# The last additions of a graph network kernel, shared between VectorE and GpSimd

## What was changed

VectorE takes both last low halves of chunk 4 one after the other, ahead of its additions, and then finishes the tiles 10 to 24 only. GpSimd waits for `wsel` and then handles the chunks 0 and 1, each with two instructions of 125 x 1280 elements: `y * wsel` in place, where `wsel` is a column for each tile, broadcast over its 256 elements, and then the addition to `acc`. The stores go out in the order 2, 3, 0, 1, 4, out of an unrolled loop.

```diff
+POOLED = 2
...
-        with sp.Fori(0, NC) as i:
-            sp.wait_ge(sem("final_done"), i * G + G)
+        for c in (2, 3, 0, 1, 4):
+            if c < POOLED:
+                sp.wait_ge(sem("pool_finished"), c + 1)
+            else:
+                sp.wait_ge(sem("final_done"), (c - POOLED) * G + G)
             for lo, hi in PARTS_OF_ROWS:
-                sp.dma_start(od[lo:hi, bass.ds(i * G, G), :], accv[lo:hi, bass.ds(i * G, G), :]).then_inc(
+                sp.dma_start(od[lo:hi, c * G:(c + 1) * G, :], accv[lo:hi, c * G:(c + 1) * G, :]).then_inc(
                     sem("stored"), 16)
...
+        pool.wait_ge(sem("wsel_ready"), 1)
+        for c in range(POOLED):
+            pool.wait_ge(sem("yffn_evac"), c * G + G)
+            chunk, y = accv[:, c * G:(c + 1) * G, :], x_rows[:, c * G:(c + 1) * G, :]
+            done.did(pool.tensor_tensor(y, y, free(wsel, c * G, [[1, G], [0, D]]), ALU.mult))
+            done.settle()
+            pool.tensor_tensor(chunk, chunk, y, ALU.add).then_inc(sem("pool_finished"), 1)
...
-        done.did(dve.tensor_tensor(wsel, pref, wv, ALU.mult))
-        done.settle()
+        dve.tensor_tensor(wsel, pref, wv, ALU.mult).then_inc(sem("wsel_ready"), 1)
+        take_low(NC - 1, 6)
+        take_low(NC - 1, 7)
+        dve.wait_ge(sem("wsel_ready"), 1)
         dve.wait_ge(sem("xn2_added"), NC)
-        for m in (6, 7):
-            take_low(NC - 1, m)
-            for t in range((m - 6) * 2 * G, (m - 5) * 2 * G):
-                finish(t)
+        for t in range(POOLED * G, T - G):
+            finish(t)
         for t in range(T - G, T):
             take_y(t)
             finish(t)
```

## What the kernel has to compute

```python
x = x + gnn(xn, edge_index, ...) + mix(xn[None], ...)[0]
x = x + ffn(_layernorm(x, axis=-1)[None], ...)[0]

# ffn
weights = (einsum('bsd,do->bso', x, wr) + br)[..., 0]
_, idx = top_k(weights, k)               # sel_idx = idx[:, :k - 1]
h = gelu(einsum('bkd,dh->bkh', sel, w1) + b1)
y = (einsum('bkh,hd->bkd', h, w2) + b2) * w_sel[..., None]
processed = zeros_like(x).at[batch_idx, sel_idx].set(y)
return processed + x
```

## Where the time went without the edit

| | |
|---|---|
| median of 3 runs | 1969.75 us (1967.97 to 1970.26) |
| the profiled execution | 1971.26 us, its span 1969.4 us |
| busy in the span: TensorE, VectorE, ScalarE, GpSimd | 1326.1, 838.1, 499.3, 534.0 us |
| VectorE and GpSimd busy, 1950 to 1956 us | 5.90 and 0.00 us |
| VectorE and GpSimd busy, 1956 to 1962 us | 5.93 and 0.00 us |
| the 16 DMA engines' share, 1950 to 1956, 1956 to 1962 and 1962 to 1970 us | 0.20, 0.93, 0.49 |

### Profiler output for the unedited kernel

The page is one execution under the profiler, slowest core; times in us unless marked ns, Lnnn a source line. Parts: engine busy times, 40 slices in busy tenths (PEclk is TensorE's granted clock), DMA queues, the critical chain, the costliest instruction groups (busy, mean ns, idle before and its releaser), DMA issues.

```text
span 1969.4 us, 20167 instructions
## 1 busy us (share of the span) xinstructions
PE 1326.1 (67%) x7097; PEld 881.0 (45%) x7097; DVE 838.1 (43%) x1503; ACT 499.3 (25%) x922; POOL 534.0 (27%) x537
## 2 busy tenths in 40 slices
PE   3950111201211178886999999999999998896896
PEld 1530011000100045554566666666666665564775
DVE  6760000000000067777455555532222227887785
ACT  3040000000101045541222222213222221233882
POOL 1187777666676600000000000000000009303200
PEclk9975555555555589997999999999999999998998
DMA  8810000000000000003322222221222214441002
GB/s 254 268 59 0 0 1 0 0 0 1 0 0 0 0 1 1 0 1 87 89 58 71 58 64 66 55 84 50 62 63 63 63 51 125 111 111 32 1 1 66
DMA packets 46191, 99.51 MB, mean 51 GB/s; under 512 B 19078, under 2 KB 31251, under 8 KB 46001
## 3 DMA queue, kind: packets, MB, share of 16 engines
q1 hardware_dynamic: 32814, 98.55, 17.6%
q0 software_dynamic: 13312, 0.13, 0.5%
HBM read 75.79 MB, written 22.85 MB: 50 GB/s over the span
## 4 chain that ended last, share of the span: by engine, by line
PE 46%; DVE 17%; another core or an unknown queue 15%; issue 15%; ACT 4%; DMA 1%; POOL 1%; SPq 0%; DVEq 0%; ACTq 0%; POOLq 0%
PE psum L1592 44%; DVE scr L1152 3%; DVE scr L897 2%; PE psum L1896 1%; DVE scr L1110 1%; POOL acc L550 1%; DVE big L783 1%; DVE scr L1103 1%; DVE big L1087 1%; DVE scr L1114 1%; DVE scr L1100 1%; DVE scr L1097 1%; DMA rows<-in_x 1%; DVE acc L1169 1%
## 5 line engine op out<-in xcount | busy, mean ns | idle before, releaser
L529 POOL DMA_INDIRECT counts<-big,eidx x416 | 426.3, 1025 | 249.0 <-issue 167.6
L1592 PE MATMUL psum<-big,wm 128*128 128x313 f32 x312 | 105.5, 494 | 271.4 <-issue 159.1
L1592 PE MATMUL psum<-rows,scr 125*125 125x512 f16 x1250 | 278.3, 381 | 11.6 <-DVE scr L1100 9.4
L1592 PE MATMUL psum<-big,scr 125*125 125x512 f16 x1250 | 278.5, 379 | 1.0 <-DVE big L1004 1.0
L1592 PEld LDWEIGHTS psum<-rows,scr 125*125 125x125 f16 x1250 | 170.2, 137 | 113.6 <-DVE scr L1100 10.2
L1592 PEld LDWEIGHTS psum<-big,scr 125*125 125x125 f16 x1250 | 169.7, 136 | 95.4 <-DVE big L1004 1.5
L1592 PEld LDWEIGHTS psum<-big,wm 128*128 128x128 f32 x312 | 66.9, 220 | 309.2 <-issue 174.3
L545 POOL MEMSET big<- 128x4 f16 x1 | 0.1, 115 | 696.0 <-PE psum L1592 696.0
L1592 PE MATMUL psum<-wb,scr 128*125 128x512 f16 x600 | 137.5, 379 | 1.4 <-DVE scr L987 1.4
L1592 PEld LDWEIGHTS psum<-wb,scr 128*125 128x125 f16 x600 | 80.9, 136 | 46.0 <-DVE scr L987 1.9
L1592 PE MATMUL psum<-wb,big 128*125 128x256 f16 x600 | 76.3, 282 | 23.8 <-DVE big L1163 21.1
(11 more groups left out here) (360 smaller groups left out, 2059.1 us busy)
## 6 DMA issues: line engine op xcount, KB each, us to landing
scr<-counts SPq DMA_DIRECT2D x75, 683.6 KB
counts<-wb SPq DMA_DIRECT2D x25, 683.6 KB
counts<-big,eidx POOLq DMA_INDIRECT x416
scr<-counts SPq DMA_DIRECT2D x75, 79.3 KB
scr<-in_x SPq DMA_DIRECT2D x25, 125.0 KB
rows<-in_x SPq DMA_DIRECT2D x5, 560.0 KB
out<-acc SPq DMA_DIRECT2D x5, 560.0 KB
wb<-in_w SPq DMA_DIRECT2D x1, 2048.0 KB
```

The lines of the kernel that those rows point to most:

```text
L529: pool.indirect_dma_start(cells, bass.IndirectOffsetOnAxis(ap=eidx[:, r * EQ + g:r * EQ + g + 1], axis=0), evalue[:, at_c:at_c + 1], None, ...
L1592: return pe.matmul(o, l, r, start=start, stop=stop)
```

## Timing with the edit

Run time stayed within half a per cent, up by 0.36%.

The changed kernel takes 1975.92 us, the median of 42 runs (1971.06 to 1994.61), against 1969.85 us before (42 runs, 1960.88 to 1982.34). The ratio is 1.0036, with a 95% interval of 1.0026 to 1.0046: slower by about 6 us. The ratio lies a little above that of the medians, 1.0031; the set holds three executions of 1992.84 to 1994.61 us, where that of before has none above 1982.34.

The account below looks back on a forecast made before the run. VectorE was taken to bound the end: 1950.8 + 10.1 + GpSimd's 11.8 gives 1972.7, with the 4.5 us tail 1977.2, and with the stores 1979. Predicted: 1978.5 us, range 1974 to 1981.5.

Parts of the forecast that it names:

- The main cause: Last stretch: VectorE's two-tensor instructions stand still while GpSimd's run, so 10.1 us and 11.8 us of work add up.
- The stores: End of kernel: first store waits for chunk 2, near 1966; five chunks take 11.2 us, giving 1979 instead of 1977.2.
- the serial sum: Last stretch: 1950.8 + 10.1 (VectorE) + 11.8 (GpSimd) gives 1972.7 us for the later engine, 1977.2 with the tail.
- The rival in the prediction: Last stretch: the broadcast multiplication doesn't hold VectorE up, only adds do; about 1972 us; within 0.2% had chance 0.13.
- A large gain: Whole kernel: a gain of over 0.2% was called hardly possible even if nothing excluded anything; faster had chance 0.02.
- the case without exclusion: End of kernel: the two last chunks would still be stored back to back behind GpSimd, near 1970.5 us.

## Afterwards

### Why the prediction was right

**The main cause.** The prediction said that VectorE's instructions with two tensors from SBUF stand still while GpSimd's two-tensor instructions run, so that the work of the two adds up. That is what costs the time. With GpSimd's four instructions working on data that nobody uses, and nobody waiting for them, VectorE's last addition came 19.47 us after `wsel`, the row weights, was ready; with those four left out it came at 10.11 us. The 9.4 us are a standstill: in the change itself two low halves take 3.71 us in place of 1.64, and ten additions 11.36 in place of 4.04. Handing ten additions over saves 4.0 us, so the last addition moves by 5.3 us, from 14.17 to 19.48 us behind `wsel`. With memsets of nearly the same total length in GpSimd, and the same waits of the stores for it, VectorE lost nothing, and the kernel was no slower than before (ratio 0.9998, 0.9972 to 1.0024). These three kernels leave the selected FFN rows of the chunks 0 and 1 out of the sum; VectorE's own work is that of the change.

**The shared ports.** On the page "SBUF — State Buffer", section "Who interferes with whom", the Trainium skill says that a VectorE instruction with two SBUF inputs contends with a GpSimd instruction that reads SBUF, not with one that only writes it, and that the pair of ports which the two engines share is held for a whole instruction. The traces agree: ten additions took 11.36 us with GpSimd's tensor_tensors beside them and 4.04 us with its memsets, and each addition that began beside a tensor_tensor took 2.5 to 3.1 us in place of 0.48. That it is the reading that counts is the page's statement; the memsets differ from the tensor_tensors in more than that.

**The stores.** The prediction said that they add to it, as chunk 2, the first in the queue, would be finished late. It gave this 1.8 us, an end at 1979 in place of 1977.2. This held: the end came 6.2 us behind the last addition in place of 4.5. With the stores put in the order 0 to 4 it came at 4.4, and the stretch from `wsel` to the end fell from 25.65 to 23.9 us, leaving out 1.8 of the 7.0 us that it had grown by. One trace gives such a tail only to about 0.6 us. Where all five chunks wait for one late chunk, the 11 us of their data are no longer hidden.

**The size.** 1978.5 us were predicted and 1975.92 measured, a slowdown of 8.8 us forecast (over the 1969.75 known then) against 6.1. The mis-sized term is the serial sum. The prediction took GpSimd's whole 11.8 us as lost to VectorE, and put chunk 2's readiness near 1966, 15 us behind `wsel`; its store was issued 13.0 us behind. From there to the end it took 12.7 us, where the prediction had 13.2. GpSimd's 11.8 us, from its first start to its last end, came out right in part by luck: the prediction put in the multiplication by a broadcast column at the price of an add, 2.94 us, and it took 2.50 us, which paid for its two waits of about 0.4 us. But the 11.8 us cost VectorE only 9.4, or 2.35 for each instruction, because one VectorE instruction still went through for each of GpSimd's. The trace of before already showed a loss below the full 2.94 us: beside one add of GpSimd, a VectorE instruction of 256 elements took 3.02 us in place of 0.48, which is 2.5 us more. With one chunk in GpSimd the last addition comes at 16.76 us, 2.6 us later than before, half of the 5.3 for two.

The sum was also counted in the time of the trace, whose span of 1969.4 us is 1.9 us shorter than the 1971.26 us of that execution, and its end was then given as a device time. It did little harm, because that execution was 1.5 us slower than the median: the span and the median before, 1969.75, happened to lie 0.35 us apart.

**The rival in the prediction.** It was that the multiplication, with its broadcast operand, would not hold VectorE up, and the time be about 1972 us. It failed. The two adds took 3.33 and 2.94 us, 6.3 together, and VectorE lost 9.4, more than the adds alone could take. Beside the first multiplication a low half took 2.93 us in place of 0.87, and beside the second, of 2.50 us, VectorE got one addition through, as beside each add.

**A large gain is out of reach.** The prediction held that a gain of over 0.2% was hardly possible even with no exclusion. With GpSimd's work left out altogether the stretch is 16.4 us in place of 18.67, so 2.3 us or 0.12% of the span; the measured ratio, 0.9979, allows 0.07 to 0.35%, so the runs don't settle the bound of 0.2%. The memset kernel, nearest to a GpSimd that works unhindered, had 17.9 us; placed behind the `wsel` of the trace before, that ends at 1968.7, and not near 1970.5 as the prediction had it for the case without exclusion, because GpSimd was done 11.05 us behind `wsel` and not at the 12.8 that it took. Putting the two low halves first and unrolling the stores, with GpSimd's part left out and all 25 additions on VectorE, was neutral (ratio 0.9998).

### What to carry to other kernels

Before work goes to an idle GpSimd, find places in the trace where its instruction of that kind overlaps with the VectorE instructions it would run beside, and see whether those get longer. If they do, most of GpSimd's time is added to VectorE's (9.4 of 11.8 us here), and with about 2.4 us lost for each instruction that spares VectorE 1.0 us, the hand-over loses. Order stores by when their data is ready, and where executions differ by more than the effect, compare traces from an event just ahead of the change, not by their spans.

### What the runs showed of the hardware that was not expected

- The standstill is wider than two-tensor instructions on both sides. In the kernel before, GpSimd's tensor_scalar of one tensor held up a low half, 2.64 us in place of 0.87, and a VectorE tensor_scalar of 125x256 f32 elements, 2.78 us, where it takes 0.29 us alone. An instruction with one operand in PSUM and one in SBUF ran at its usual 0.48 us beside the same GpSimd instruction:

```profile
1774.00 3.44 POOL L569 TENSOR_SCALAR scr<-big 125x1280 f32<-125x1280 f32 x1 [60.49 <-PE psum L1972]
1774.29 0.48 DVE L1100 SCALAR_TENSOR_TENSOR scr<-psum,col,scr 125x256 f32<-125x256 f32 x1
1774.81 2.78 DVE L1103 TENSOR_SCALAR scr<-scr 125x256 f32<-125x256 f32 x1
...
1786.98 0.29 DVE L1103 TENSOR_SCALAR scr<-scr 125x256 f32<-125x256 f32 x1
...
1847.60 3.44 POOL L569 TENSOR_SCALAR scr<-big 125x1280 f32<-125x1280 f32 x1 [22.22 <-PE psum L1972]
...
1848.61 2.64 DVE L1163 SCALAR_TENSOR_TENSOR big<-big,col 128x626 f16<-128x626 f32 x1
1851.10 1.26 POOL L571 CAST scr<-scr 125x1280 f16<-125x1280 f32 x1
1851.17 3.46 DVE L1152 TENSOR_SCALAR_CACHE_REDUCE scr<-scr,col 125x3125 bf16<-125x3125 f32 x1
```

- The counting instruction, a tensor_scalar that also accumulates, took its 3.46 us beside GpSimd too (the last two rows). So it depends on the form of the VectorE instruction, which a trace shows row by row.
- A long GpSimd instruction does not starve VectorE wholly: in the stretch of the change one VectorE instruction passed for each of GpSimd's, and GpSimd's add waited some 0.4 us for one of VectorE's (3.33 us against 2.94).
- The start of the last stretch varies: 1950.73, 1943.85, 1945.14, 1949.34, 1945.36, 1950.32, 1946.63 and 1943.14 us in the eight traces of this case, with the same work ahead of it. Between the traces of before and after the difference of 6.9 us goes back mainly to the first scatter, which started 6.35 us apart. That scatter started at 88.3 to 89.3 us in the three kernels in which GpSimd has no new work at the end, and at 81.9 to 85.6 us in the five others. Whether this is chance or comes with GpSimd's longer program, eight traces can't tell. For the main result it matters little, as the medians differ by 6.1 us and the stretches by 7.0.
